# Experts' first weights made in pieces, a new prologue, zero products on TensorE and last outputs by pairs

## What was changed

- The first weights' high part is made by ScalarE in the prologue, one expert at a time, with the layer norm's scale taken as the activation's scale; a transfer copies it to the other 64 partitions. The low part is made by VectorE in four pieces in the first chunk.
- The bias rows come from 8 products that add into 8 partitions, then three short operations of VectorE on 8 x 256 elements, and 16 transfers that put them into two rows of `w1_low`.
- In the prologue ScalarE takes both image copies and loads the Gelu table early; VectorE's steps are in another order, and the router's parts go into the first chunk.
- TensorE multiplies zeros (`keep_clock`, 128 x 512) at four places of the prologue and at places of the end.
- At the end, the last half chunk's outputs are transposed and summed in three parts.
- The tables of places are new for all chunks.

```diff
+FILL = [16, 8, 10, 10]
+FILL_LAST = [6, 2, 6, 3]
...
+            sp.wait_ge(s_w1h, E)
+            sp.dma_start(w1_high[C:P, :], w1_high[0:C, :]).then_inc(s_w1d, 16)
+            sp.wait_ge(s_zero, 3)
+            sp.wait_ge(s_bias, 2)
+            for row, part in ((C, b1_high), (NR - 1, b1_low)):
+                for e in range(E):
+                    sp.dma_start(w1_low[row:row + 1, e * HID:(e + 1) * HID], part[e:e + 1, :]).then_inc(s_w1d, 16)
...
+            def bias_rows():
+                dve.wait_ge(s_lnb_ps, 1)
+                link(dve.tensor_tensor(b1_sum[:], m_ps[1][0:E, 0:HID], b1_in[:], ALU.add))
+                ins = dve.tensor_scalar(b1_high[:], b1_sum[:], W1_SCALE, None, ALU.mult)
...
-            def scale_w1():
-                dve.wait_ge(s_lnb_ps, HR)
-                for e in range(E):
-                    ins = dve.tensor_scalar(w1_raw[:, e * HID:(e + 1) * HID], w1_raw[:, e * HID:(e + 1) * HID],
-                                            lng_t[:, e:e + 1], W1_SCALE, ALU.mult, ALU.mult)
...
-                dve.tensor_tensor(w1_low[0:C, :], w1_raw, w1_high[0:C, :], ALU.subtract)
-                dve.scalar_tensor_tensor(w1_low[NR - 1:NR, :], bias_1, W1_SCALE, w1_low[C:C + 1, :],
-                                         ALU.mult, ALU.subtract).then_inc(s_w1, 1)
+            def low_w1(n):
+                dve.wait_ge(s_w1h, 2 * n + 2)
+                for e in range(2 * n, 2 * n + 2):
+                    dve.scalar_tensor_tensor(w1_low[0:C, e * HID:(e + 1) * HID], w1_raw[:, e * HID:(e + 1) * HID],
+                                             lng_s[:, e:e + 1], w1_high[0:C, e * HID:(e + 1) * HID],
+                                             ALU.mult, ALU.subtract).then_inc(s_w1, 1)
...
             selections()
             conv_stats(0)
             project_low(0)
             conv_norm(0)
+            dve.wait_ge(s_x_rest, N_X)
+            input_stats(1)
             selection_rows()
-            dve.wait_ge(s_vz, 1)
-            image_out(0)
             positions(0)
             clamps(0)
             cells(0)
-            columns(0)
             rows(0)
             fractions(0)
             products(0)
+            columns(0)
+            input_norm(1)
             edges(0)
             tap_weights(0)
             column_weights(0)
-            for half in range(2):
-                dve.tensor_scalar(w_r_high[half * C:(half + 1) * C, :], w_r[0:C, :], W1_SCALE, None, ALU.mult).then_inc(s_wr, 1)
...
-            dve.wait_ge(s_x_rest, N_X)
-            input_stats(1)
-            input_norm(1)
...
+            def high_w1():
+                act.wait_ge(s_wd, N_WD)
+                act.wait_ge(s_lngs, 1)
+                for e in range(E):
+                    act.activation(w1_high[0:C, e * HID:(e + 1) * HID], w1_raw[:, e * HID:(e + 1) * HID], ACT.Identity,
+                                   scale=lng_s[:, e:e + 1]).then_inc(s_w1h, 1)
...
             project_high(0)
+            high_w1()
+            act.activation(ex[:, 0:1], still[:, 0:1], ACT.Gelu)
...
+            def keep_clock(to, n):
+                for _ in range(n):
+                    pe.matmul(to, still[:, 0:P], still[:], start=True, stop=True)
...
+            pe.wait_ge(s_still, 1)
+            keep_clock(ga_ps[0][:], FILL[0])
             pe.transpose(m_ps[1][0:C, 0:K2 + 2], rows_in[:], ident[0:K2 + 2, 0:K2 + 2]).then_inc(s_cols, 1)
             pe.wait_ge(s_zero, 1)
             input_t(0)
+            keep_clock(ga_ps[0][:], FILL[1])
...
+            keep_clock(ga_ps[0][:], FILL[2])
             pe.wait_ge(s_ident, 2)
             conv_t(0)
...
             offsets(0)
+            bias_product()
+            keep_clock(ga_ps[0][:], FILL[3])
...
             gather(CHUNKS - 1, NP - 1)
+            keep_clock(m_ps[0], FILL_LAST[0])
             for half in range(2):
                 samples_t(CHUNKS - 1, half)
+                keep_clock(m_ps[0], FILL_LAST[1])
                 project_out(CHUNKS - 1, half)
             for half in range(2):
+                keep_clock(m_ps[0], FILL_LAST[2 + half])
                 experts_t(CHUNKS - 1, half)
...
+            outputs_t_last(0)
             expert_out(CHUNKS - 1, E - 1, CHUNKS)
-            outputs_t(CHUNKS - 1, 1)
+            outputs_t_last(1)
+            outputs_t_last(2)
```

More of the change, by code:

```diff
@@ L48 @@
 ROUND = 1.5 * 2.0 ** 23
[L52 to L71, removed]
@@ L81 @@
[L81 to L87, removed]
@@ L88 @@
-ACT_LAST = {"pad_image": 5, "project_high": 13.5, "image_out": 11.5, "conv_gelu": 12.5, "tap_exp": 19, "hat_x": 19,
+PE_FIRST = {"input_t": 1.5, "convolve": [4, 4.5, 5, 7.5], "project": 4, "image_t": [9, 11.5], "conv_t": 15,
+            "offsets": 15.5, "table": [26.5, 28.5], "samples_t": 10.5, "project_out": 0, "experts_t": 12.5, "router": 9,
+            "expert_in": [6, 12.5, 12.5, 14.5, 15.5, 21, 25, 27, 31.5, 34.5, 34.5, 34.5, 34.5, 34.5, 34.5, 34.5],
+            "expert_out": [11.5, 14, 15, 18.5, 20.5, 23, 25.5, 26], "outputs_t": [25, 35], "b2": 25}
@@ new lines @@
+ACT_FIRST = {"pad_image": 2.5, "project_high": 6.5, "image_out": 9.5, "conv_gelu": 14.5, "tap_exp": 21.5, "hat_x": 25.5,
+             "samples_out": 3, "zn_out": 19.5, "router_exp": 2.5,
+             "hidden": [2, 11, 13, 13, 13.5, 18, 23, 24, 31, 33, 33.5, 33.5, 33.5, 33.5, 33.5, 33.5],
+             "outputs_out": [31, 27.5]}
+DVE_FIRST = {"input_stats": 26.5, "input_norm": 32, "input_low": 0.5, "conv_stats": 9, "project_low": 7, "conv_norm": 13,
+             "image_out": 10.5, "positions": [15.5, 16], "rows": [18, 18, 18, 21], "edges": 23, "columns": 21,
+             "tap_weights": [24.5, 28], "lane_sum": [10, 10, 19, 19, 28.5, 28.5, 1, 2], "residual": 5, "inner_norm": 7,
+             "zn_low": 0, "route": [8, 13.5, 14.5], "expert_weights": 16, "b2": 25, "bias_rows": 4, "router_parts": 0,
+             "w1_low": [10, 14.5, 19.5, 24.5], "outputs_in": [26, 15.5]}
@@ new lines @@
+POOL_FIRST = {"tap_tree": [5, 9, 26, 34], "combine": [34.5, 21], "conv_rstd": 7.5, "inner_rstd": 12, "input_rstd": 30.5}
+PE_MIDDLE = {"input_t": 0, "convolve": [4, 6.5, 7.5, 7.5], "project": 5, "image_t": [10.5, 11.5], "conv_t": 13,
+             "offsets": 15.5, "table": [30.5, 35.5], "samples_t": 3.5, "project_out": 4, "experts_t": 8.5, "router": 12.5,
+             "expert_in": [11, 12.5, 13.5, 14.5, 16.5, 18.5, 19.5, 21, 23, 24, 25.5, 26, 28, 29, 30, 31],
+             "expert_out": [17.5, 19, 20.5, 23, 27, 28, 30.5, 32.5], "outputs_t": [25.5, 35.5], "b2": 35.5}
@@ new lines @@
+POOL_MIDDLE = {"tap_tree": [15.5, 16, 24.5, 35.5], "combine": [35, 35.5], "conv_rstd": 15.5, "inner_rstd": 0,
+               "input_rstd": 29}
+PE_LAST = {"input_t": 10, "convolve": [3.5, 6.5, 11.5, 12.5], "project": 2.5, "image_t": [8, 18.5], "conv_t": 13.5,
+           "offsets": 9.5, "table": [28, 19.5], "samples_t": 4.5, "project_out": 5, "experts_t": 9, "router": 12.5,
+           "expert_in": [12, 13, 14, 15.5, 18.5, 18.5, 19.5, 20.5, 22.5, 23.5, 24.5, 26, 28, 28.5, 29.5, 30.5],
+           "expert_out": [17.5, 18.5, 20.5, 23, 26.5, 27, 31.5, 32], "outputs_t": [25, 34.5], "b2": 23}
@@ L190, in build @@
         b2_col = sb("b2_col", [P, E // 2])
+        b1_in = sb("b1_in", [E, HID])
+        b1_sum = sb("b1_sum", [E, HID])
+        b1_high = sb("b1_high", [E, HID], F16)
+        b1_low = sb("b1_low", [E, HID], F16)
+        lng_s = sb("lng_s", [C, E])
+        still = sb("still", [P, NT], F16)
         ident = const[:, CI["ident"][0]:CI["ident"][1]]
@@ L313, in outputs_ps @@
         def outputs_ps(d, i, m):
-            return z_ps[m // 2 % 2][:] if d == CHUNKS - 1 and i == 1 else m_ps[2 + m // 2 % 2]
+            if d == CHUNKS - 1 and i == 1:
+                return m_ps[0] if m % 4 == 3 else z_ps[m // 2 % 2][:]
+            return m_ps[2 + m // 2 % 2]
         def outputs_t_ps(d, i, t):
@@ L782, in keep_b2, with router_parts @@
                 dve.tensor_copy(b2_col[:], m_ps[0][:, 0:E // 2]).then_inc(s_b2, 1)
-            def scale_w1():
-                dve.wait_ge(s_lnb_ps, HR)
-                for e in range(E):
-                    ins = dve.tensor_scalar(w1_raw[:, e * HID:(e + 1) * HID], w1_raw[:, e * HID:(e + 1) * HID],
-                                            lng_t[:, e:e + 1], W1_SCALE, ALU.mult, ALU.mult)
[L789 to L793, removed]
-                dve.tensor_tensor(w1_low[0:C, :], w1_raw, w1_high[0:C, :], ALU.subtract)
-                dve.scalar_tensor_tensor(w1_low[NR - 1:NR, :], bias_1, W1_SCALE, w1_low[C:C + 1, :],
-                                         ALU.mult, ALU.subtract).then_inc(s_w1, 1)
+            def low_w1(n):
[4 more added lines that the diff above has]
+                                             ALU.mult, ALU.subtract).then_inc(s_w1, 1)
+            def router_parts():
+                for half in range(2):
+                    dve.tensor_scalar(w_r_high[half * C:(half + 1) * C, :], w_r[0:C, :], W1_SCALE, None, ALU.mult).then_inc(s_wr, 1)
+                dve.wait_ge(s_wr, 2)
```

(106 more changed lines are left out.)

95 lines of the change are left out of this document (45 added, 50 removed).

## The program it belongs to

```python
# x: (8, 16, 16, 64)
x_proj = inputs @ w_in + b_in                       # inputs: layer norm of x
x1 = gelu(layernorm(depthwise_3x3(inputs) + dw_bias) * ln_gamma + ln_beta)
offset = x1 @ w_off + b_off                         # 2 per group and tap
mask = softmax(x1 @ w_mask + b_mask)                # over the 9 taps
out = sum over taps of bilinear(x_proj, position + offset) * mask
x = x + out @ w_out + b_out
# experts, D = 64, HID = 256, E = 8
xn = layernorm(x)
xe = xn[None] * ln_g[:, None, :] + ln_b[:, None, :]
h = gelu(einsum('end,edh->enh', xe, W1) + b1[:, None, :])
y = einsum('enh,ehd->end', h, W2) + b2[:, None, :]
x = x + (weights of the top two of softmax(xn @ Wr + br)) * y, summed
```

## The kernel as it stood

| | before |
|---|---|
| median of 3 runs | 349.82 us |
| profiled execution, its own time | 350.32 us |
| its span | 348.3 us |
| TensorE products busy | 281.8 us (81%) |
| VectorE busy | 249.8 us (72%) |
| ScalarE busy | 262.6 us (75%) |
| GpSimd busy | 104.4 us (30%) |
| mean granted TensorE clock | 0.908 |
| chain that ended last | PE 41%, DVE 27%, ACT 19%, issue 8%, POOL 3%, DMA 1% |

### Profiler output for the unedited kernel

One profiled execution on the slowest core, in us unless ns is written; L12 is line 12 of the kernel. 1 busy time (PEld: TensorE's weight loads), 2 busy tenths in 40 slices (PEclk: granted clock), 3 DMA queues, 4 the chain that ended last, 5 costly groups with the idle time before them and its releaser, 6 DMA issues.

```text
span 348.3 us, 8436 instructions
## 1 busy us (share of the span) xinstructions
PE 281.8 (81%) x3306; PEld 188.9 (54%) x3306; DVE 249.8 (72%) x715; ACT 262.6 (75%) x477; POOL 104.4 (30%) x110
## 2 busy tenths in 40 slices
PE   1560799895589988998999799979878999965892
PEld 0450466563356766565577575646656556643461
DVE  5869846977996798989587989694657535356533
ACT  3253457789889789999997889978978988943761
POOL 4000605040405251217073331250724406072000
PEclk9955569997679999999999999989999999985898
DMA  7200000000000000000000000000000000000000
GB/s 166 69 2 0 0 2 2 2 2 2 0 0 4 2 5 2 0 2 9 0 4 11 0 2 2 3 8 2 2 8 2 2 3 2 8 3 8 2 0 15
DMA packets 5030, 3.09 MB, mean 9 GB/s; under 512 B 4538, under 2 KB 4735, under 8 KB 4927
## 3 DMA queue, kind: packets, MB, share of 16 engines
q1 hardware_dynamic: 4992, 2.57, 3.2%
HBM read 2.04 MB, written 0.52 MB: 7 GB/s over the span
## 4 chain that ended last, share of the span: by engine, by line
PE 41%; DVE 27%; ACT 19%; issue 8%; POOL 3%; DMA 1%; POOLq 0%; ACTq 0%; SPq 0%; DVEq 0%
ACT wk L1127 6%; PE zl_ps L1336 5%; PE zh_ps L1333 4%; PE m_ps L1426 4%; DVE prod L754 4%; ACT wk L1122 4%; PE ga_ps L1351 3%; PE ga_ps L1353 3%; PE ga_ps L1352 3%; PE m_ps L1409 3%; PE m_ps L1411 3%; PE m_ps L1311 2%; ACT h_all L1149 2%; DVE samp L769 2%; PE m_ps L1260 2%
## 5 line engine op out<-in xcount | busy, mean ns | idle before, releaser
L1122 ACT ACTIVATE wk<-zh_ps 128x512 f16<-128x512 f32 x144 | 86.8, 603 | 30.6 <-PE zh_ps L1333 29.2
L754 DVE TENSOR_TENSOR prod<-ga_ps,wx 128x480 f32<-128x480 f32 x96 | 61.7, 652 | 50.4 <-PE ga_ps L1353 50.1
L1351 PE MATMUL ga_ps<-v_all,wk 128*128 128x80 f16 x576 | 79.4, 206 | 9.9 <-DVE prod L754 8.3
L1127 ACT ACTIVATE wk<-zl_ps 128x512 f16<-128x512 f32 x144 | 86.9, 603 | 0.0
L1353 PE MATMUL ga_ps<-v_all,wk 128*128 128x80 f16 x576 | 79.5, 207 | 0.0
L1352 PE MATMUL ga_ps<-v_all,wk 128*128 128x80 f16 x576 | 79.5, 207 | 0.0
L465 POOL TENSOR_TENSOR prod<-prod 128x960 f32<-128x960 f32 x16 | 35.5, 2217 | 145.9 <-DVE prod L754 145.9
L1351 PEld LDWEIGHTS ga_ps<-v_all,wk 128*128 128x128 f16 x576 | 58.6, 102 | 21.3 <-issue 8.7
L1352 PEld LDWEIGHTS ga_ps<-v_all,wk 128*128 128x128 f16 x576 | 59.2, 103 | 9.8 <-issue 2.1
L1333 PE MATMUL zh_ps<-tab,sel_hi 128*128 128x512 f16 x144 | 57.8, 401 | 7.6 <-ACT wk L1122 6.2
L1336 PE MATMUL zl_ps<-tab,sel_lo 128*128 128x512 f16 x144 | 57.8, 401 | 3.7
(11 more groups left out here) (246 smaller groups left out, 504.2 us busy)
## 6 DMA issues: line engine op xcount, KB each, us to landing
h_all<-in_W SPq DMA_DIRECT2D x1, 512.0 KB
w_s<-in_W SPq DMA_DIRECT2D x1, 512.0 KB
x_tok<-in_x SPq DMA_DIRECT2D x1, 384.0 KB, 4.3
out_dram<-x_tok SPq DMA_DIRECT2D x6, 64.0 KB, 1.6
const<-in_table SPq DMA_DIRECT2D x1, 218.0 KB, 3.1
vec<-in_vectors SPq DMA_DIRECT2D x1, 132.5 KB
x_tok<-in_x SPq DMA_DIRECT2D x1, 128.0 KB, 2.3
out_dram<-x_tok SPq DMA_DIRECT2D x4, 32.0 KB, 1.5
```

The costliest lines, as they stand in the source:

```text
L754: dve.tensor_tensor(prod[q % 2][:].rearrange("p k n -> p (k n)")[:, f * PB * NV:(f + 1) * PB * NV] .rearrange("p (n c l) -> p n c l", n=PB ...
L1122: act.activation(wk[n % WR][:, 0, :], zh_ps[:], ACT.Relu, scale=W_SCALE).then_inc(s_wkh, 1)
L1127: act.activation(wk[n % WR][:, 1, :], zl_ps[:], ACT.Relu, scale=W_SCALE).then_inc(s_wkl, 1)
L1351: pe.matmul(to, w_h, high, start=True, stop=False)
```

## Measured

New time over old: 0.9361, so faster.

| | before | changed, first series | changed, second series |
|---|---|---|---|
| median | 349.65 us (4 runs) | 327.07 us (326.60 to 328.41, 4 runs) | 329.70 us (328.42 to 330.66, 4 runs) |
| ratio to the kernel before | 1 | 0.9361 (0.9332 to 0.9391) | 0.9432 (0.9396 to 0.9467) |
| profiled execution, its own time | 350.32 us | 327.07 us | 328.89 us |
| its span | 348.3 us | 325.3 us | 327.1 us |
| mean granted clock | 0.908 | 0.982 | 0.977 |

The kernel is 22.6 us faster than before. The second series is the same kernel, timed again after the other experiments. The kernel before was timed beside each batch of runs; its medians there lie between 349.65 and 350.11 us.

A forecast was written before the change was run, and what follows sets the result against it. It took VectorE's weight making until about 44 us, then VectorE in the first chunk, as bounds. Prologue minus 6, first chunk minus 6, middle 0, end about 2 and 1.5 gave about minus 15.5, some lost: 335.5 us, range 328.5 to 342.5.

The forecast's parts named there:

- First chunk, forecast minus 6: First chunk: VectorE loses about 10 us and gets back about 4.5, ScalarE loses three copies; counted as minus 6 us.
- The rival: First chunk: zero products hold TensorE's clock there; without them over 8 us slower, 335 us or more; no chance given.
- Prologue, forecast minus 6: Before the first chunk: VectorE's moved steps, faster offset products, earlier convolution and transposes, early Gelu table; sum minus 6 us.
- The next input's statistics: Prologue: they leave VectorE's last steps with router's parts and GpSimd wait; of about 4 us only about 1 stays.
- the 1.5 forecast: Prologue: offset products of 3.23 us take about half when zero products keep the clock, minus 1.5 us.
- the forecast's other side: Prologue and middle chunks: too few zeros delay products about 3 us, TensorE stalls 3 us per chunk; about 352 us, slower 0.03.
- the sum allowed up to 1.5 us: Prologue: the 16 zero products at the start may delay the first transposes by up to 1.5 us.
- End, forecast minus 3.5: End of the kernel: full clock gives about 2 us, outputs by pairs minus 1.5 us.
- forecast 2: End: projections and first expert products run slow at a clock of 0.59; full clock gives about 2 us.
- a forecast of 1.5 for the outputs by pairs: End: outputs by pairs shorten the closing multiplication of 1.29 us and the additions behind it, minus 1.5 us.
- Later chunks, forecast 0, give or take 1: Middle chunks: only places in the order change, so 0 us, give or take 1.
- The 1.2 us taken off the sum: Whole sum: some of the saving is caught by ScalarE, which takes over both image copies and the pieces; 1.2 us.

## Afterwards

### Why the prediction was wrong

The forecast was 335.5 us, from a sum of minus 15.5 us with a little taken off, and 328.5 us as the lower end. Measured were 327.07 us; the span fell by 23.0 us. The direction and the stages were right, and the first chunk was mis-sized. Stages are told below by VectorE's 96 multiplications of gathered values, 24 to a chunk, each of which frees a buffer for TensorE: the first chunk runs from the first of them to the first of the second chunk.

- **First chunk, forecast minus 6, measured minus 11.3 (68.74 to 57.41 us). This is the step that failed.** The forecast said "the chunk is held by VectorE and by TensorE at half clock" and then counted only the instructions that leave VectorE and ScalarE, about one for one. The main cause of the measured outcome is the making of the experts' first weights: with that alone put back whole in the first chunk the kernel took 339.8 us, and the chunk 67.66 us, 10.25 more. Only 3.3 us of VectorE's and 5.4 us of ScalarE's busy time come back with it, but TensorE's busy time grows from 47.24 to 55.97 us at a granted clock of 0.85 instead of 0.97. At two clock levels, full and half, that is an estimate of 20 us at half instead of 3.4.
- What the forecast left out is that long unbroken work on VectorE and on ScalarE keeps TensorE waiting, and that the clock is then low for the products behind. In the kernel before, the chunk's chain of waits goes through ScalarE's copy of the bias row (1.91 us from 92.81 us), with the clock at half from 93 to 100 us; VectorE's two last subtractions, from 95.89 us, came when it had already fallen. How much of the 10.25 us belongs to ScalarE's copies and how much to VectorE's work wasn't separated. For VectorE's spacing alone there is a run: with the new pieces, of unchanged amount, put at one place, the chunk took 2.9 us more and the clock was 0.50 at 84 to 92 us, where it is 0.96 with the pieces apart.
- The new places in the first chunk are a second cause: with them alone put back the chunk took 5.8 us more and the kernel 332.55 us. The forecast gave them nothing. The two shares overlap and can't be added. The later chunks' places have a part at the chunk's edge: the last step before the second chunk took 4.47 us before, 2.87 in the changed kernel, and 4.58 in it with these places put back.
- The rival, that zero products hold the clock through the first chunk, does not stand in the one execution without them that was traced: the chunk took 57.37 us there and the clock at 80 to 100 us was 0.91, as in the changed kernel. The three other executions of that kernel took 2.2 to 3.3 us longer, and where isn't known.
- **Prologue, forecast minus 6, measured minus 5.3** in the first series of runs and minus 3.5 in a second one of the same kernel. The forecast's own terms add up to minus 5 to 6. The router's parts and GpSimd's power for the next input left the path, as said. The next input's statistics did not: they stand on the first series' chain for 1.1 us from 19.58 us. The offset products took 1.73 us at full clock against 3.25 without zeros, the 1.5 forecast, but the prologue gained less: without any zeros it was already 3.2 us shorter than before (42.86 us), and the zeros gave 2.0 us more in the first series and 0.2 in the second. In the second series the new bias products and the ten zeros behind them ran at half clock, 5.36 and 3.91 us, and held up the features by 1.8 us. That is part of the forecast's other side, zeros that are too few to hold the clock and delay real products. The first 16, for which the sum allowed up to 1.5 us, took 6.12 us, but the transposes they held up began at 7.28 us instead of 6.65.
- **End, forecast minus 3.5, measured minus 4.9.** The zeros gave 2.2 us (forecast 2): without them the end took 36.31 instead of 34.09 us. From the end of the last Gelu to the end of the execution the time fell from 7.95 (340.35 to 348.3) to 6.53 us (318.77 to 325.3), 1.4 us against a forecast of 1.5 for the outputs by pairs. The remaining 1.3 us fit the new places of the last chunk: put alone into the kernel before they shortened the end by 1.3 us, and lengthened the fourth chunk by 1.1.
- **Later chunks, forecast 0, give or take 1, measured minus 1.5** between the traces. That is no fair price of the new places there. By chunks it is minus 1.1, minus 1.5 and plus 1.1 us, and the 1.5 of the third chunk go with one fall of the clock to half at 233 to 237 us in the kernel before, which the changed kernel's traces don't have. Two variants of the changed kernel, edited only up to the end of the first chunk (weights whole; pieces at one place), had such a fall behind it and took 1.6 us more there. Put back in the changed kernel the old later places cost 5.6 to 8.3 us by the medians; the new ones put into the kernel before gave 1.8. The forecast treated places as if they had a worth of their own.
- The 1.2 us taken off the sum, because ScalarE takes over both image copies, weren't lost in the first series: none of these copies is on its chain of waits, and ScalarE is free for 3.0 of the 4 us between 28 and 32 us. In the second series all four of them are on the chain, for 2.6 us from 20.61 us on, and the prologue was 1.8 us longer. So that term has a ground, which the first series doesn't show.

By stages the forecast missed 5.3 us in the first chunk, 1.5 behind it, 1.4 at the end, gave 0.7 too much to the prologue, and took off 1.2 that wasn't lost: 8.7 of 23.0. In the second series of runs the changed kernel had a median of 329.70 us, which would lie inside the range; the first chunk was 57.43 us in it too, so the mis-sized term is the same.

The chain of waits in the changed kernel shows what is left there (start, length, step), and behind it the clock at the same place:

```profile
60.09 2.74 DVE w_low L818 x2
...
79.08 1.84 DVE mask L759
80.94 1.00 DVE mask L760
81.94 1.39 DVE w_low L818 x2
```
```profile
80.00:84.00 4.00, 3.16 (x23) 1.49 (x20) 3.96 (x7) 3.18 (x7) 2.50 (x3) 0.66 0.00 0
```

VectorE still holds the chain for most of 60 to 84 us, and the one dip of the clock that is left in the chunk (0.66 at 80 to 84 us) lies there.

The Trainium skill's page "TensorE: Matmul & The Clock Gate" (section "Part 1: The HAM clock gate") tells that TensorE's clock is either 1.2 or 2.4 GHz by how busy it has been. The traces agree in the two levels: with VectorE's pieces in one lump the granted clock was 0.50 at 84 to 92 us, and in the changed kernel it is 1.00 from 40 to 80 us.

### What to carry to other kernels

Where several engines hand work to each other in a ring and TensorE's clock has fallen in that stretch, work that leaves the holding engines can be worth more than its busy time on any of them: here 3.3 us of VectorE and 5.4 us of ScalarE were worth 10.25 us. Break long work on the engines that free TensorE's buffers and make its operands into pieces, and look at the granted clock and at when it fell: a long instruction that runs at half clock need not be the one before which the clock fell. Zero products pay where TensorE really waits (2.2 us at the end); on the path, and at half clock, they cost their own time (3.91 us for ten). Before a difference between two traces is put down to an edit, see whether a single fall of the clock makes it: one was worth 1.6 us in chunks that nobody had edited.

### What the runs showed of the hardware

- The same VectorE instruction took 0.47 us or 2.43 us by what GpSimd did (durations: minimum, median, maximum):

```profile
L818 DVE SCALAR_TENSOR_TENSOR w_low<-h_all,lng_s,w_high x8: 468/470/2428, 53.8 to 82.9; 64x256 f16<-64x256 f32 x8
```

  VectorE's and GpSimd's timelines in the changed kernel, where a pair of pieces met GpSimd's additions, and another pair that did not:

```profile
60.01 2.82 DVE L818 SCALAR_TENSOR_TENSOR w_low<-h_all,lng_s,w_high 64x256 f16<-64x256 f32 x2
```
```profile
60.17 2.38 POOL L489 TENSOR_TENSOR prod<-prod 128x960 f32<-128x960 f32 x1 [6.71 <-DVE prod L780]
```
```profile
53.85 0.86 DVE L818 SCALAR_TENSOR_TENSOR w_low<-h_all,lng_s,w_high 64x256 f16<-64x256 f32 x2
```

  The pair lasted until GpSimd's addition had ended at 62.55 us, 2.0 us longer than the pair alone. The Trainium skill's page "SBUF — State Buffer" (section "SBUF: two separate sides") says that a VectorE operation with two SBUF inputs and a GpSimd operation take turns on a shared pair of ports for a whole instruction. The trace agrees: both of its inputs are in SBUF, as are GpSimd's.
- In the first 12 us the profile gives a clock of 1.00 while the first zero products ran slower than later ones: 16 took 6.12 us, 0.38 each, and the next 8 took 1.89 us, 0.24 each.

```profile
1.10 6.12 PE L1434 MATMUL ga_ps<-still 128*128 128x512 f16 x16 [1.10 <-POOL still L502]
...
7.77 1.89 PE L1434 MATMUL ga_ps<-still 128*128 128x512 f16 x8
```

- The same program reached its first multiplication at 40.82 us with the clock at 1.00 from 20 to 30 us, and at 42.63 us with it at 0.63 and 0.51 from 24 to 32 us. So a difference of 2 us between the traces of two such kernels need not come from what was edited.
